# Attention denominators inverted by VectorE, and some key copies moved to ScalarE

### Which function is being tuned?

```python
scores = jnp.einsum('bhqd,bhkd->bhqk', Q, K)
scores = jnp.clip(scores, -80.0, 80.0)
scores = jnp.where(causal, scores, -jnp.inf)
weights = jax.nn.softmax(scores / jnp.sqrt(jnp.float32(d_qk)), axis=-1)
attn = jnp.einsum('bhqk,bhkd->bhqd', weights, V)
...
x = _layernorm(x + attn @ W_O)
x = _layernorm(x + ffn(x))    # 8-bit fake-quantised weights, gelu, low-rank side path
```

### What does the change do?

The logarithm and exponential on ScalarE are replaced by one reciprocal on VectorE, read from DEN in PSUM and written to RD. It stands in VectorE's program at the unit where the logarithm stood in ScalarE's, and the multiplication by RD one unit after it. TensorE waits for that reciprocal before it writes DEN again, and adds a block's first unit into DEN one unit later than before, after the values of the second. For the next pair's production during pairs 4 to 6 (next pair 5, 6 and 7), ScalarE copies the keys after the queries; for the others VectorE still does.

```diff
@@ constants
-LN_AT = {block_end(n) + LAG: n for n in range(4 * NPAIR)}
-EXP_AT = {g + 1: n for g, n in LN_AT.items()}
-NORM_AT = {g + 2: n for g, n in LN_AT.items()}
+RECIP_AT = {block_end(n) + LAG: n for n in range(4 * NPAIR)}
+NORM_AT = {g + 1: n for g, n in RECIP_AT.items()}
...
+KEYS_ON_SCALAR = (5, 6, 7)
@@ TensorE
+        def place(g):
+            c, u = g // NU, g % NU
+            qb = TILES[u][0]
+            return c, u, qb, 4 * c + qb, u in FIRST_OF, u + 1 == QB_END[qb]
+
+        def values(g):
+            c, u, qb, n, first, last = place(g)
...
+        def sum_up(g):
+            c, u, qb, n, first, last = place(g)
+            kts = TILES[u][1]
             if first and n:
-                e.wait_ge(s_dln, n)
+                e.wait_ge(s_rd, n)
             for kt, qlo, ext, at in parts(u):
                 lq = qlo - 512 * qb
                 for i in range(2):
...
                                   start=first, stop=last and kt == kts[-1])
             mm.then_inc(s_pv, 1)
+
+
+        def attend(g):
+            values(g)
+            if g and g % NU in FIRST_OF:
+                return
+            if g > 1 and (g - 1) % NU in FIRST_OF:
+                sum_up(g - 1)
+            sum_up(g)
@@ ScalarE
-        def logarithm(n):
-            e.wait_ge(s_pv, block_end(n) + 1)
-            if n >= 2:
-                e.wait_ge(s_nrm, n - 1)
-            e.activation(RD[n % 2][:, :], DEN[:, 0:512], AF.Ln).then_inc(s_dln, 1)
-
-        def reciprocal(n):
-            e.wait_ge(s_dln, n + 1)
-            e.activation(RD[n % 2][:, :], RD[n % 2][:, :], AF.Exp, scale=-1.0).then_inc(s_rd, 1)
...
-                if a in LN_AT:
-                    logarithm(LN_AT[a])
-                if a in EXP_AT:
-                    reciprocal(EXP_AT[a])
             elif kind == "next":
                 to = staged(e, a, nb)
                 e.wait_ge(s_prd, 8 * a + 2 * nb - 7)
                 e.copy(to[:, 0:512], BK[ring(j, 0)][:, 0:512]).then_inc(s_qcp, 1)
-        logarithm(4 * NPAIR - 1)
-        reciprocal(4 * NPAIR - 1)
+                if a in KEYS_ON_SCALAR:
+                    e.wait_ge(s_prd, 8 * a + 2 * nb - 6)
+                    e.copy(to[:, 512:1024], BK[ring(j, 1)][:, 0:512]).then_inc(s_kcp, 1)
@@ VectorE
+        def reciprocal(n):
+            e.wait_ge(s_pv, block_end(n) + 1)
+            if n >= 2:
+                e.wait_ge(s_nrm, n - 1)
+            e.reciprocal(RD[n % 2][:, :], DEN[:, 0:512]).then_inc(s_rd, 1)
...
-                if then == "next":
+                if then == "next" and c not in KEYS_ON_SCALAR:
                     to = staged(e, c, nb)
...
             if g in NORM_AT:
                 normalise(NORM_AT[g])
+            if g in RECIP_AT:
+                reciprocal(RECIP_AT[g])
...
+        reciprocal(4 * NPAIR - 1)
         normalise(4 * NPAIR - 1)
```

More of the change, by code:

```diff
@@ L283, in build @@
     s_pv = sem("s_pv")
-    s_dln = sem("s_dln")
     s_rd = sem("s_rd")
@@ L671, in produce @@
                 mm.then_inc(s_prd, 1)
-        def attend(g):
+        def place(g):
             c, u = g // NU, g % NU
             qb = TILES[u][0]
-            n = 4 * c + qb
-            first, last = u == 0 or TILES[u - 1][0] < qb, u + 1 == QB_END[qb]
+            return c, u, qb, 4 * c + qb, u in FIRST_OF, u + 1 == QB_END[qb]
+        def values(g):
+            c, u, qb, n, first, last = place(g)
             if g == 0:
@@ L736, in sums @@
                 if nb == 0:
-                    e.wait_ge(s_dln, 4 * NPAIR)
+                    e.wait_ge(s_rd, 4 * NPAIR)
                 elif nb == 1:
```

### What does the profiler show before the change?

The page is one execution under the profiler, slowest core; times in us unless marked ns, Lnnn a source line. Parts: engine busy times, 40 slices in busy tenths (PEclk is TensorE's granted clock), DMA queues, the critical chain, the costliest instruction groups (busy, mean ns, idle before and its releaser), DMA issues.

```text
span 986.6 us, 23885 instructions; the slowest of 8 cores (983.4 to 986.6 us)
## 1 busy us (share of the span) xinstructions
PE 934.9 (95%) x8172; PEld 650.9 (66%) x8172; DVE 552.5 (56%) x1161; ACT 604.2 (61%) x1005; POOL 65.7 (7%) x113
## 2 busy tenths in 40 slices
PE   4899999999999998999999999999999999999995
PEld 1343555555555555443787888888888888888884
DVE  4449888887999997789995024042240422404214
ACT  1347999999999999788532443524435244352442
POOL 4000111111222211100000000000000000000000
PEclk9999999999999999999999999999999999999998
DMA  9931555555788859853483001010010000101002
GB/s 130 169 108 45 162 170 160 147 166 156 231 246 231 251 163 314 223 206 109 171 274 112 2 12 34 1 34 12 12 33 2 33 13 12 33 2 34 12 12 76
DMA packets 44548, 106.43 MB, mean 108 GB/s; under 512 B 6480, under 2 KB 22096, under 8 KB 44048
## 3 DMA queue, kind: packets, MB, share of 16 engines
q0 software_dynamic: 15504, 52.96, 21.0%
q1 hardware_dynamic: 28928, 51.94, 16.8%
HBM read 97.54 MB, written 8.39 MB: 107 GB/s over the span
## 4 chain that ended last, share of the span: by engine, by line
PE 73%; ACT 10%; issue 6%; DVE 6%; DMA 4%; POOL 0%; ACTq 0%; DVEq 0%; SPq 0%; POOLq 0%
PE RING L850 18%; PE RING L825 13%; PE RING L654 11%; PE OB L825 5%; PE DEN L697 5%; PE OB L689 4%; ACT PT L943 3%; PE DEN L825 2%; DMA XA<-xP 2%; PE RING L667 2%; PE RING L610 2%; PE RING L636 2%; ACT HH L1003 2%; PE RING L770 1%; DMA STG<-wPRr 1%
## 5 line engine op out<-in xcount | busy, mean ns | idle before, releaser
L850 PE MATMUL RING<-HH,RTP 128*128 128x256 bf16 x1952 | 225.0, 273 | 2.6 <-ACT HH L1003 2.6
L943 ACT ACTIVATE PT<-RING 128x1024 bf16<-128x1024 f32 (+1 forms) x227 | 216.7, 1010 | 3.5 <-PE RING L654 2.0
L850 PEld LDWEIGHTS RING<-HH,RTP 128*128 128x128 bf16 x1952 | 189.6, 98 | 31.8 <-issue 9.7
L654 PE MATMUL RING<-QK 96*64 96x512 bf16 (+7 forms) x1280 | 199.7, 351 | 8.4 <-DVE QKS L1170 1.1
L825 PE MATMUL RING<-XA,RTF 128*128 128x256 bf16 x1376 | 160.1, 273 | 0.4 <-ACT HH L1003 0.4
L654 PEld LDWEIGHTS RING<-QK 96*64 96x64 bf16 (+1 forms) x1280 | 85.2, 108 | 104.7 <-issue 81.0
L825 PEld LDWEIGHTS RING<-XA,RTF 128*128 128x128 bf16 x1376 | 132.0, 98 | 21.3 <-issue 5.1
L1003 ACT ACTIVATE HH<-RING,BFCS,SML 128x256 bf16<-128x256 f32 x172 | 84.0, 572 | 88.8 <-PE RING L836 45.1
L1189 DVE TENSOR_SCALAR PT<-PT 128x1024 bf16<-128x1024 bf16 (+3 forms) x288 | 106.1, 378 | 31.1 <-ACT PT L943 23.9
L697 PE MATMUL DEN<-PT,ONES 128*64 128x512 bf16 (+3 forms) x640 | 114.2, 346 | 2.9 <-ACT RD L897 2.9
L689 PE MATMUL OB<-PT,VP 128*64 128x512 bf16 (+3 forms) x640 | 114.0, 346 | 0.5 <-DVE PT L1189 0.4
(11 more groups left out here) (202 smaller groups left out, 1110.2 us busy)
## 6 DMA issues: line engine op xcount, KB each, us to landing
STG<-wFCr POOLq DMA_DIRECT2D x32, 512.0 KB, 4.4
STG<-wPRr POOLq DMA_DIRECT2D x32, 512.0 KB, 5.6
QX<-wFCr SPq DMA_DIRECT2D x20, 512.0 KB, 6.1
STG<-wPRr SPq DMA_DIRECT2D x20, 512.0 KB, 5.1
XR<-xP POOLq DMA_DIRECT2D x16, 512.0 KB, 7.8
QK<-QKS SPq DMA_DIRECT2D x112, 64.0 KB, 3.5
out<-OST SPq DMA_DIRECT2D x56, 128.0 KB, 1.9
STG<-wFCr SPq DMA_DIRECT2D x12, 512.0 KB, 8.6
```

The costliest lines, as they stand in the source:

```text
L654: mm = e.matmul(BK[ring(j, half)][64 * hf:64 * hf + 64, at:at + ext], KH[c % 2][i][0:rows, 128 * kt + 64 * hf:128 * kt + 64 * hf + 64], QH ...
L850: e.matmul(dnb(t, dc), RTP[dc][:, 128 * f:128 * f + 128], HH[:, TC * f:TC * f + TC], start=(f == 0), stop=False)
L943: e.activation(heads2(pt, 0, ext), heads2(RING[:, 512 * lo:512 * lo + 1024], 0, ext), AF.Exp, scale=ISQ).then_inc(s_exp, 1)
```

### What were the times without the change?

| | before |
|---|---|
| time, median of 3 | 987.42 us |
| profiled execution: time; span of its slowest core | 988.17 us; 986.6 us |
| TensorE busy | 934.9 us, 95% |
| ScalarE busy | 604.2 us, 61% |
| VectorE busy | 552.5 us, 56% |
| chain that ended last | PE 73%, ACT 10%, issue 6%, DVE 6% |

### What did the forecast say?

VectorE was to become the attention stage's bound: 136 us of reciprocals, less 8 of keys, less 40 to spare, about 88 us at most; some 85 us was taken, giving 1072 us, range 974 to 1095 us.

### Did it help?

Change in run time: +8.5%.

The changed kernel takes 1071.01 us (median of 4, 1070.56 to 1074.87); before is 987.42 us in the same comparison (median of 3, 986.93 to 988.14). The ratio is 1.0854, 95% interval 1.0822 to 1.0886: 8.5% slower. All times here are medians of fast executions; some executions of the same kernels fall into a slower state of the chip (one of the kernel before took 1065.28 us) and are left out.

The account below looks back on a forecast made before the run.

Parts of the forecast that it names:

- What the reciprocal costs: Attention stage, VectorE: one 128x512 reciprocal estimated at about 4.4 us, 31 of them in the stage 136 us.
- The sum: VectorE in the attention stage: 136 us of reciprocals, less 8 of keys, less 40 to spare; growth about 88 us at most.
- Who waits for what: Attention stage: TensorE waits for clipped weights and the denominators' bank, which one unit of delay (1.1 us) does not cover.
- The keys: Attention stage: 12 key copies moved from VectorE to ScalarE, 0.68 us each on VectorE, some 8 us.
- The other side: Attention stage: reciprocal at copy rate, 0.68 us, fits VectorE; TensorE's 14.6 idle us shrink by some 8, giving 979 us.

### Why was the prediction right, and where its terms were not?

The forecast was slower, 1072 us in a range of 974 to 1095, and 1071.0 us was measured. The main cause it named is shown: VectorE's reciprocal of a 128x512 tile is long, 3.35 us, where ScalarE's logarithm and exponential together took 1.35 us of another engine. With a plain copy of the same tile (0.68 us) in its place and all else of the change kept, the kernel took 980.07 us, so the length of this instruction costs 91 us. That the sum came within 1 us of the measured time is luck: two of its steps were off, in opposite directions.

Point by point:

- **What the reciprocal costs.** The forecast put it at 4.4 us, from 8.3 ns a column. It gave as the source a difference of 9 ns between two instructions of one element, but 9 ns a column would be 4.8 us and, by the same sum, a stage some 100 us longer; the 8.3 ns come from no row of the trace. Measured were 3.35 us: from pieces of 176 columns (1239 ns) and the whole of 512 (3343 ns, both from SBUF) it is (3343 - 1239) / 336 = 6.3 ns a column, about six times the 1.04 ns that the forecast estimated for a copy. This is the term that was mis-sized: 32 of them are 107 us and not 141. The Trainium skill, page "VectorE: DVE Perf Modes", section "First, the fixed hardware budget", says that the reciprocal is an iterative divide in hardware, with a repeat count of 8. The trace agrees in that a column costs far more than in a copy, but the repeat count is not the price in copies: measured are six copies' time a column, not eight.
- **The sum.** The forecast added up VectorE's new work less what it had to spare. With 3.35 us that is 31 x 3.35 - 8 - 40 = 56 us, and gives 1043 us. The kernel lost 84 us. The step that was missing is that work in one long piece costs more than its length: clips, key copies and multiplications queue behind it while TensorE waits for them. With the denominators copied out by ScalarE and the reciprocal cut in three pieces the kernel took 1041.6 us, close to that sum (VectorE busy 342 of 352 us); with the same copy and the reciprocal whole it took 1078.9 us. The reciprocal, put some 33 us too high in all, and the missing term, some 28 us, nearly cancelled; the rest is that 85 us was taken where the sum gave 88.
- **Who waits for what.** Named were waits for the bank of denominators and for clipped weights. In the changed kernel nearly all showed at the bank, 70.6 us, and 0.4 us at clips. But the bank is not the cause: when ScalarE handed it back early, the waits moved to key copies (38.8 us), clips (16.7 us) and the multiplication (8.3 us), and the kernel took 1078.9 us.
- **The keys.** The 12 key copies moved to ScalarE were put at 8 us of VectorE's work. With them alone put back on VectorE the kernel took 1087.0 us, 16 us more.
- **The other side.** For a reciprocal at the rate of a copy 979 us was given, as TensorE's idle time of 14.6 us would shrink by some 8. With a copy in its place the kernel took 980.07 us, so the small gain of the rest was sized well. How it comes about was not: TensorE's idle time in the stage went from 14.5 to 11.7 us, only 2.8 us less, and the other 5 us are less busy time (282.2 instead of 287.3 us), which no run explains.
- **The clock.** It was in no term. TensorE's granted clock in the stage fell from 1.00 to 0.94, and its busy time rose by 17.5 us. It comes with the waits: where they were gone (the copy in the reciprocal's place) the clock was 1.00 again. How much of the 84 us it costs is open, as TensorE also stood idle for 79 us of the stage, in which slower matmuls may be absorbed.

How the loss divides: some 50 us by the sum of VectorE's work and some 30 us by its coming in pieces of 3.35 us. The profile of the changed kernel gives 47 us (VectorE busy 348.9 us, the old stage 301.8 us) and 35 us (its idle time); the run with three pieces gives 54 and 29 us (1041.6 against 987.4 and 1071.0 us), but it also has ScalarE's copy and a later multiplication, so the division is good to some microseconds only. When 64 us of other VectorE work were left out, the changed kernel came down by 30 us, to 1041 us, and the one with pieces by 34 us, to 1007.4 us: the two parts are not independent of one another.

### What carries over to other kernels?

Before work is moved from a full engine to one with time to spare, its cost on the new engine has to be known for the size that is used: one row at full size is worth more than a difference of nanoseconds between rows of one element, and where no row exists the choice of engine is a guess. A long instruction on an engine that feeds others in order can cost twice, as here: once by its length and once by what queues behind it; the share of idle time says only whether the first fits. A wait named in the profile is where the delay shows: handing the waited-for buffer back early is the test of whether it is also the cause.

### What did the runs show of the hardware?

VectorE's reciprocal in float32 runs at about 6.3 ns a column, 3.35 us for 128x512, from PSUM (3351 ns) as from SBUF (3343 ns); a copy of that shape takes 0.68 us.

The granted clock fell in a stage where TensorE was still busy 79% of the time. In 40 us stretches of the changed kernel (columns: length, then busy us and instructions of TensorE's matmuls and weight loads, VectorE, ScalarE and GpSimd, mean granted clock, DMA share, GB/s):

```profile
140.00:180.00 40.00, 29.65 (x238) 15.61 (x234) 34.97 (x49) 24.20 (x33) 3.27 (x6) 0.87 0.35 100
180.00:220.00 40.00, 31.97 (x306) 18.41 (x306) 36.73 (x62) 29.63 (x41) 4.76 (x8) 1.00 0.45 128
...
340.00:380.00 40.00, 28.82 (x272) 16.61 (x274) 39.35 (x58) 28.78 (x41) 6.54 (x10) 1.00 0.71 199
...
420.00:460.00 40.00, 30.03 (x248) 17.22 (x250) 35.76 (x68) 25.13 (x33) 4.34 (x8) 0.84 0.62 188
```

A mean of 0.87 is a mixture of the two levels, 2.4 GHz for most of the stretch and 1.2 GHz for the rest. Stretches of 4 us inside the first of these show the levels apart:

```profile
148.00:152.00 4.00, 1.46 (x12) 0.42 (x6) 4.00 (x5) 0.82 (x2) 0.24 (x1) 0.78 0.49 148
152.00:156.00 4.00, 4.00 (x21) 2.04 (x21) 3.42 (x8) 2.11 (x3) 0.53 (x1) 0.50 0.28 68
...
168.00:172.00 4.00, 4.00 (x45) 2.51 (x40) 3.46 (x9) 3.95 (x7) 0.53 (x1) 1.00 0.42 111
```

The timeline has the same four matmuls of two units in a row, at either level:

```profile
153.44 1.09 PE L654 MATMUL RING<-QK 96*64 96x512 bf16 x4
...
155.14 1.09 PE L654 MATMUL RING<-QK 96*64 96x512 bf16 x4
```

```profile
170.19 0.63 PE L654 MATMUL RING<-QK 96*64 96x512 bf16 x4
...
171.06 0.63 PE L654 MATMUL RING<-QK 96*64 96x512 bf16 x4
```

TensorE was busy 1.46 of the 4 us in which the clock fell. In the next 4 us it was busy throughout, at 0.50, and a unit took 1.70 us (153.44 to 155.14); at 1.00, also busy throughout, it took 0.87 us (170.19 to 171.06). So a busy share by itself hides the lost clock. The Trainium skill, page "TensorE: Matmul & The Clock Gate", Part 1, says that the chip passes only part of the clock's pulses when the array has been little busy of late. This trace agrees for the stage as a whole, 0.94 with 70.6 us of waits for the reciprocal and 1.00 in the run that had 3.9 us of them, but not by the busy share of a stretch: the one from 340 to 380 us, with the least busy time of the four, kept 1.00. Which idle times bring the clock down is left open by these rows.
